# Head-pair attention: ScalarE rounds each exponential in the step that made it, in place of one step later

## The diff under test

ScalarE's program rounds the exponential of step n directly behind it, in step n. The rounding of the last step, which stood behind the loop, goes into it. Data, tiles, semaphores and the number of instructions stay. `round_e` still waits for the exponential that it reads, which is now the instruction before it.

```diff
                     nc.scalar.activation(e[slot][:, :, lo:], ps[:, :, lo:], ACT.Exp, scale=scale).then_inc(exp_done, 1)
-                    if n:
-                        round_e(i, b, n - 1)
-                    elif before:
-                        round_e(*before, NS - 1)
+                    round_e(i, b, n)
 
             for n in splits:
                 split(0, 0, n)
             over_units(act, unit)
-            round_e(last, 1, NS - 1)
             copy_out(last, 1, 1)
```

## What the kernel has to compute

```python
q, k, v = heads(x @ Wq), heads(x @ Wk), heads(x @ Wv)     # 16 heads of 64
scores = q @ k.T * 64 ** -0.5, masked above the diagonal
o = softmax(scores) @ v
return o @ Wo
```

## Where the time went without the edit

| | |
|---|---|
| time, median of 3 | 2314.58 us |
| the profiled execution | 2312.99 us, span 2311.4 us |
| mean granted clock of TensorE | 0.913 |
| PE busy | 1950.7 us (84%) |
| DVE busy | 1588.5 us (69%) |
| ACT busy | 1132.2 us (49%) |
| POOL busy | 761.3 us (33%) |
| exponentials (L1463) | 192, 155.7 us busy |
| roundings (L1448) | 192, 160.7 us busy |
| subtractions on POOL (L1306) | 192, 350.5 us busy |

### Profiler output for the unedited kernel

One profiled execution on the slowest core, in us unless ns is written; L12 is line 12 of the kernel. 1 busy time (PEld: TensorE's weight loads), 2 busy tenths in 40 slices (PEclk: granted clock), 3 DMA queues, 4 the chain that ended last, 5 costly groups with the idle time before them and its releaser, 6 DMA issues. The chain is left out here.

```text
span 2311.4 us, 39037 instructions
## 1 busy us (share of the span) xinstructions
PE 1950.7 (84%) x12097; PEld 1210.2 (52%) x12097; DVE 1588.5 (69%) x3396; ACT 1132.2 (49%) x2099; POOL 761.3 (33%) x500
## 2 busy tenths in 40 slices
PE   5799999479999999999624469999986599998998
PEld 3267777246666666666412233444445334443776
DVE  6879999555555556555388666776737577774898
ACT  1055555235555555555412123666653246666554
POOL 0356767225555655555300020000014200000665
PEclk9899999679999999999867577999998679999999
DMA  1066666100000000000000041101022500110664
GB/s 41 0 142 149 144 143 143 29 3 4 1 2 2 0 2 2 0 2 0 11 0 0 1 139 27 29 14 27 14 60 54 145 15 15 28 27 2 154 148 105
DMA packets 56434, 105.48 MB, mean 46 GB/s; under 512 B 10132, under 2 KB 38324, under 8 KB 49192
## 3 DMA queue, kind: packets, MB, share of 16 engines
q1 hardware_dynamic: 55640, 103.76, 19.8%
q10 hardware_dynamic: 720, 0.79, 0.1%
HBM read 89.90 MB, written 14.55 MB: 45 GB/s over the span
## 5 line engine op out<-in xcount | busy, mean ns | idle before, releaser
L1306 POOL TENSOR_TENSOR a_e_lo_sb<-a_e_sb,a_e_hi_sb 128x1024 fp32r<-128x1024 f32 x192 | 350.5, 1834 | 340.1 <-ACT a_e_hi_sb L1448 340.0
L1993 ACT ACTIVATE a_e_sb<-a_ps 128x512 f32<-128x512 f32 (+3 forms) x784 | 344.0, 495 | 220.9 <-PE a_ps L1881 123.1
L2065 DVE TENSOR_REDUCE a_neg_max_sb<-a_pm 128x1 f32<-128x512 f32 (+3 forms) x768 | 381.8, 550 | 101.5 <-PE a_pm L1842 66.2
L989 POOL TENSOR_TENSOR e_hidden_sb<-e_prod_sb,e_share_sb 128x512 f32<-128x512 f32 x224 | 336.9, 1523 | 158.1 <-DVE e_prod_sb L953 134.0
L1840 PE MATMUL a_pm<-a_k_sb,a_q_sb 96*128 96x512 bf16 (+3 forms) x768 | 256.1, 351 | 26.9 <-DMA a_k_sb<-a_k_parts 22.8
L962 DVE TENSOR_TENSOR e_hid_lo_sb<-e_hidden_sb,e_hid_hi_sb 128x512 fp32r<-128x512 f32 x224 | 268.1, 1199 | 0.2
L1463 ACT ACTIVATE a_e_sb<-a_ps 128x1024 f32<-128x1024 f32 x192 | 155.7, 811 | 205.0 <-PE a_ps L1359 205.0
L1878 PE MATMUL a_ps<-a_q_sb,a_k_sb 97*128 97x512 bf16 (+3 forms) x768 | 246.2, 333 | 5.9 <-ACT a_e_sb L1993 5.5
L915 ACT ACTIVATE e_silu_sb<-e_pg 128x512 f32<-128x512 f32 x224 | 134.2, 599 | 198.2 <-PE e_pu L845 198.2
L1799 POOL COPY a_vv_sb<-a_v_sb 128x288 f32 (+1 forms) x16 | 7.1, 453 | 548.4 <-PE a_po L1909 479.2
L953 DVE TENSOR_TENSOR e_prod_sb<-e_pu,e_silu_sb 128x512 f32<-128x512 f32 x224 | 153.4, 685 | 27.5 <-ACT e_silu_sb L915 27.5
(11 more groups left out here) (332 smaller groups left out, 4034.1 us busy)
## 6 DMA issues: line engine op xcount, KB each, us to landing
e_share_sb<-e_shares SPq DMA_DIRECT2D x112, 512.0 KB, 6.3
e_gu_sb<-in_e_w SPq DMA_DIRECT2D x56, 128.0 KB, 5.5
a_q_parts<-a_q_part_sb SPq DMA_DIRECT2D x24, 256.0 KB, 3.3
a_q_sb<-a_q_parts SPq DMA_DIRECT2D x64, 96.0 KB, 3.0
e_dn_sb<-in_e_w SPq DMA_DIRECT2D x56, 64.0 KB, 6.1
a_k_parts<-a_k_part_sb SPq DMA_DIRECT2D x12, 256.2 KB, 3.9
a_k_sb<-a_k_parts SPq DMA_DIRECT2D x32, 96.1 KB, 3.3
a_k_parts<-a_k_part_sb SPq DMA_DIRECT2D x12, 256.0 KB, 3.7
```

What stands on the lines that cost most here:

```text
L989: nc.gpsimd.tensor_tensor(hidden[:, g, :], prod[g % 2][:, :], share[par][:, columns(g)], ALU.mult).then_inc(hidden_done, 1)
L1306: nc.gpsimd.tensor_tensor(e_lo[slot][:, :, lo:], e[slot][:, :, lo:], e_hi[slot][:, :, lo:].bitcast(F32), ALU.subtract).then_inc(e_split, 1)
L1993: nc.scalar.activation(e[st % E_RING][:, g, lo:], ps[n % RING][:, lo:], ACT.Exp, scale=scale).then_inc(exp_done, 1)
L2065: nc.vector.tensor_reduce(out=dst, in_=bank[:, 0:hi], op=ALU.max, axis=AX.X, negate=True).then_inc(trial_read, 1)
```

## Expected

The prediction took the order of PE's work to set the pair attention's time: 2314.6 us, less 13 us of waits for POOL, plus 1.5 us of costs, gives about 2303 us, range 2298 to 2313.

## Measured

The changed kernel takes 2304.38 us (median of 6 runs, 2299.1 to 2307.16), the kernel before, measured beside it, 2314.42 us (6 runs, 2313.76 to 2318.55). By the medians it is 10.0 us (0.4%) faster. The profiled execution has a span of 2303.1 us and a mean granted clock of 0.915.

What follows compares the result with a forecast made beforehand.

Steps and rivals of the forecast that it cites:

- The wait is 0.83 us a unit, 13 us in all: Pair attention: PE idles 0.83 us before weighing step 0, waiting for POOL; early rounding removes it, 16 units, 13 us.
- the three steps behind step 0 are short: Pair attention, each unit: steps 1 to 3 are too short to cover step 0's rounding and POOL's subtractions.
- Most of it reaches the end, since PE sets the pace: Pair attention: PE's work order sets the time, nothing else is held right behind it, so most of 13 us is gained.
- Each rounding waits for its own exponential, 0.3 us a step: ScalarE in attention: losing the 0.1 us overlap and waiting for the write costs an estimated 0.3 us a step.
- This lateness is hidden in ScalarE's idle time: ScalarE mostly idles before an exponential, hiding the 0.3 us, except behind an output copy, where PE still has work.
- the way to a slower kernel that the forecast named: Five copy or split steps a unit: 0.3 us each, 24 us less 13 gained, 2326 us; slower by over 0.2%: 0.08.
- The charge of 1 to 2 us for all costs: Attention: allowance for roundings waiting on their own exponentials, notably where a copy stands before one; 1.5 us in the sum.

## Afterwards

### Why the prediction was right

**Main cause.** The kernel is 10.0 us faster (medians 2314.42 and 2304.38 us, ratio of the means 0.9948) because PE no longer waits once in each unit of the attention for POOL's low part of the first step's exponential. A unit takes 40.01 us in place of 40.87 us. With the rounding of step 0 alone moved up, and the eleven others left one step late, the kernel took 2304.35 us; with the eleven others moved up and that of step 0 left late, it took 2313.12 us, as before.

- **The wait is 0.83 us a unit, 13 us in all: right.** The forecast took it from PE's idle time before one weighing and multiplied by 16 units. Measured were 0.86 us in each period, 12.9 us over the 15 periods. The rounding of step 0 started 1.05 us after its exponential in place of 4.73 us, and PE went on 0.90 us sooner. The forecast's reason, that the three steps behind step 0 are short (384, 256 and 128 queries), is only half of it: step 8, the fifth block of the second 512 queries, has three such steps behind it too. But in between PE weighs the full steps 5 to 7 and makes values for the next unit, so before the change 9.64 us passed from the start of its exponential (963.65) to its weighing (973.29), and POOL was done at 970.75. Behind step 0 what PE weighs is short as well (the last three steps of the unit before), and after the change only 7.48 us pass. In that time a rounding one step late and a full subtraction of 2.39 us on POOL did not fit.
- **Most of it reaches the end, since PE sets the pace: right.** In one period PE is busy for 39.5 us, before (of 40.87 us) and after (of 39.99 us). Without any change on ScalarE, 0.42 us of PE's own work (row maxima of the next unit) put ahead of that wait took 0.48 us off the period and gave 2306.9 us, against 2313.25 us of the kernel before beside it.
- **Each rounding waits for its own exponential, 0.3 us a step: mis-sized, 0.13 us.** A rounding of 1024 elements starts 1.05 us after the exponential that it reads and 0.92 us after one that it does not.
- **This lateness is hidden in ScalarE's idle time: right, and by a wide margin.** A copy of 128x512 between each exponential and its rounding delayed the roundings by 0.39 us more, and the kernel stayed at 2303.79 us with a period of 40.00 us. So the way to a slower kernel that the forecast named, 24 us from the steps with a copy or a split, was not there.
- **The charge of 1 to 2 us for all costs: right in size by luck.** It was made for exponentials that stand behind a copy; there nothing was lost. What was lost is 2.0 us in the first unit, once (18.94 and 20.92 us from its first exponential to its first copy). There the two key projections are ready when step 0's exponential ends, and the rounding now stands before their copies: the first of these copies starts 2.02 us after the exponential's start (495.93 and 497.95), not 0.92 us (490.12 and 491.04), DVE gets their low part later, and PE waits for it 1.72 us, not 0.62 us. These are the rows, the first of before, the second of after:

```profile
493.01 0.49 PE L1331 MATMUL a_pm<-a_k_hi_sb,a_q_hi_sb 64*128 64x128 f32 x4 [0.62 <-DVE a_k_lo_sb L1510]
```

```profile
499.90 0.80 PE L1331 MATMUL a_pm<-a_k_hi_sb,a_q_hi_sb 64*128 64x128 f32 x4 [1.72 <-DVE a_k_lo_sb L1506]
```

  In the same unit PE no longer waits 0.89 us for POOL, so all its idle time together grew only by 0.2 us; the other 1.8 us are matmuls that took longer at a lower granted clock, a mean of 0.84 in place of 0.91 (last section). The forecast had neither the copies of the keys nor the clock. In a later unit the first copy starts 1.98 us after the exponential before the change and 2.01 us after it, because its projection comes no earlier, and nothing is lost. With the rounding of step 0 alone moved up the first unit shows the loss too (20.50 us); with the eleven others moved up and that one left late it does not (19.07 us).

So the sum, 13 gained less 1.5, makes 11.5 us. The traces show 11.4 us less in the attention (12.9 + 0.5 - 2.0), the medians 10.0 us; the difference is within what executions differ by in parts that the change does not touch (7 us in layer 0). The gain rests on the mechanism that was forecast, the loss taken off it does not.

### What to carry to other kernels

In a pipeline with a fixed distance between producing and consuming, the distance in time is the sum of all that the consumer's engine does in between; look at the product behind which both the new steps and the old ones still being consumed are short, since there the slack is least. Short steps alone did not do it: 9.64 us passed behind step 8, 7.48 us behind step 0. One reordered instruction there was worth as much as the whole reordering. A wait that bears an engine's name can shrink without a gain when another moves in ahead of it (here from 13.3 to 7.1 us, at an unchanged 2313 us); the time from a product's start to its use tells what was won. ScalarE, busy for 24 us of a unit's 41 us, took the waits for its own results, and even 119.6 us more of work in all, without a longer period; ask instead what the reordered instruction now stands in front of, above all in the first round, where nothing else is running yet.

### What the runs showed of the hardware

A rounding on ScalarE that reads what the exponential before it wrote, with a semaphore between them, starts 0.03 us behind that one's recorded end (954.75 + 1.02, and 955.80); one that reads an older tile starts 0.11 us ahead of it (956.65 + 1.03, and 957.57). An independent instruction of one element (0.18 us) fits into this gap: with it the dependent one started at the same 1.05 us after its exponential. The Trainium skill, "ScalarE: Activation LUTs", section "What ACT_TABLE_LOAD costs", says that back-to-back ACTIVATEs overlap by about 93 ns; the 0.10 to 0.11 us here agree. The Trainium skill, "Perfetto Trace Analysis", section "DVE / Act Engine Instruction (TENSOR_ADD, Activation, etc)", says that the recorded end is the moment when the write is acknowledged and the semaphore is updated; the start of the dependent rounding 0.03 us behind that end agrees with it.

Most of the loss in the first unit is clock. These are busy times by window, from its first exponential to its first copy, before and after:

```profile
490.00:509.00 19.00, 15.45 (x108) 9.84 (x108) 9.18 (x28) 11.21 (x16) 8.51 (x5) 0.91 0.03 8
```

```profile
496.00:517.00 21.00, 17.21 (x112) 11.25 (x110) 9.18 (x28) 12.85 (x17) 10.95 (x6) 0.84 0.03 7
```

The columns are the window, its length, the busy time and count of PE, PEld, DVE, ACT and POOL, the granted clock, and DMA. With nearly the same matmuls PE is busy 1.8 us longer (15.45 and 17.21 us) and idle only 0.2 us longer (3.55 and 3.79 us), at a mean granted clock of 0.84 in place of 0.91, a mix of the two levels, 2.4 and 1.2 GHz. Both have a slow stretch: before, it began behind the wait of 0.89 us for POOL (matmuls in pairs of 128x512 from 0.65 us up to 1.06 us); after, it began behind the wait of 1.72 us for DVE and lasted longer (pairs of 64x256 took 0.28 us before and 0.42 us after). In the next unit the clock was 1.00 in both.

The same stretch in the seven profiles, with the waits for the keys' low part (DVE) and for step 0's low part (POOL):

| kernel | first unit us | PE busy us | granted clock | PE waits, us |
|---|---|---|---|---|
| before, PE's maxima put into the wait | 17.12 | 14.0 | 1.00 | DVE 0.6 |
| before | 18.94 | 15.4 | 0.91 | DVE 0.6, POOL 0.9 |
| all roundings moved up but step 0's | 19.07 | 15.7 | 0.91 | DVE 0.6, POOL 0.4 |
| step 0's rounding moved up alone | 20.50 | 16.6 | 0.83 | DVE 1.7 |
| the change | 20.92 | 17.1 | 0.84 | DVE 1.7 |
| the change, a copy of one element in between | 20.95 | 17.1 | 0.84 | DVE 1.7 |
| the change, a copy of 128x512 in between | 21.58 | 17.4 | 0.84 | DVE 2.1 |

Where step 0's rounding stands before the keys' copies the clock is 0.83 or 0.84; where it does not it is 0.91 or more. Where PE's own work goes into the wait for POOL (0.4 us for DVE is left there) no slow stretch comes at all. So in these profiles, one for each kernel, the order of the instructions goes with the clock of this unit; that the longer wait is what lowers it is argued, since no run changed that wait alone.
